# Softmax attention stepped by whole tiles, with unnormalised weights and the row sums folded on GpSimd

**Profiler page.** One profiled execution on the slowest core, in us unless ns is written; L12 is line 12 of the kernel. 1 busy time (PEld: TensorE's weight loads), 2 busy tenths in 40 slices (PEclk: granted clock), 3 DMA queues, 4 the chain that ended last, 5 costly groups with the idle time before them and its releaser, 6 DMA issues. The chain is left out here.

```text
span 2999.8 us, 39255 instructions
## 1 busy us (share of the span) xinstructions
PE 2369.5 (79%) x12748; PEld 1564.0 (52%) x12749; DVE 1289.8 (43%) x3034; ACT 1135.4 (38%) x4117; POOL 924.1 (31%) x910
## 2 busy tenths in 40 slices
PE   2899996983499949999899599998604899478797
PEld 1677773542255526766566366665202665237554
DVE  1566665662011136655222177776362010324443
ACT  0566671110133227778122176665101222024232
POOL 1566663333111125445000033333101232106500
PEclk9899997997699979999899799999656999785599
DMA  5000000001411120000000200000112333303101
GB/s 158 15 14 10 8 1 25 0 0 42 196 40 39 33 94 14 15 8 2 30 0 0 56 15 9 15 1 1 51 63 86 85 93 83 113 9 97 48 0 56
DMA packets 82761, 121.96 MB, mean 41 GB/s; under 512 B 12044, under 2 KB 66095, under 8 KB 79024
## 3 DMA queue, kind: packets, MB, share of 16 engines
q1 hardware_dynamic: 72768, 103.06, 10.6%
q0 software_dynamic: 9552, 16.95, 2.5%
q10 hardware_dynamic: 288, 0.00, 0.0%
HBM read 89.42 MB, written 31.48 MB: 40 GB/s over the span
## 5 line engine op out<-in xcount | busy, mean ns | idle before, releaser
L571 ACT ACTIVATE a_p<-a_s_ps,a_negm 128x128 f32<-128x128 f32 x1536 | 538.0, 386 | 0.3 <-DVE a_negm L434 0.3
L348 POOL TENSOR_TENSOR a_p<-a_p,a_rec 128x512 f32<-128x512 f32 x384 | 391.1, 1039 | 438.5 <-DVE a_rec L438 438.5
L571 ACT ACTIVATION_READ_ACCUMULATOR a_p<-a_s_ps,a_negm 128x1 f32 x1536 | 349.6, 228 | 0.0
L434 DVE TENSOR_REDUCE a_negm<-a_s_ps 128x4 f32<-128x512 f32 x384 | 253.0, 687 | 124.1 <-PE a_s_ps L696 119.7
L160 PE MATMUL f_h_ps<-f_xT,f_w 128*128 128x512 f32 x512 | 228.0, 604 | 10.1 <-DVE f_w2q L112 5.4
L612 PE MATMUL a_oy_ps<-a_pT,a_vp 128*32 128x128 f32 x3072 | 204.3, 276 | 27.6 <-DVE x_sb L511 27.6
L696 PE MATMUL a_s_ps<-a_kM,a_qT 32*128 32x256 f32 x1536 | 220.2, 404 | 2.7 <-ACT a_p L571 1.9
L707 PE MATMUL a_pT_ps<-c_ident,a_p 128*128 128x128 f32 x1536 | 206.1, 275 | 4.4 <-POOL a_p L348 4.1
L707 PEld LDWEIGHTS a_pT_ps<-c_ident,a_p 128*128 128x128 f32 x1536 | 177.1, 141 | 50.4 <-issue 25.9
L612 PEld LDWEIGHTS a_oy_ps<-a_pT,a_vp 128*32 128x32 f32 x3072 | 153.5, 109 | 63.1 <-DVE x_sb L511 37.5
L137 ACT ACTIVATE f_h<-f_h_ps,f_b 128x512 f32<-128x512 f32 (+1 forms) x128 | 87.9, 687 | 258.1 <-PE f_h_ps L160 258.1
(11 more groups left out here) (340 smaller groups left out, 4085.2 us busy)
## 6 DMA issues: line engine op xcount, KB each, us to landing
ce_w<-in_f_w SPq DMA_DIRECT2D x16, 1024.0 KB, 7.8
a_cT<-in_ctxT SPq DMA_DIRECT2D x16, 512.0 KB, 4.0
ga_nm<-neg_max_dram SPq DMA_DIRECT2D x64, 128.0 KB, 3.1
slot_rows<-pad SPq DMA_DIRECT2D x13, 387.0 KB, 11.2
ro_xs<-slot_rows SPq DMA_DIRECT2D x39, 129.0 KB, 2.0
rows_dram<-rows SPq DMA_DIRECT2D x4, 1056.0 KB, 12.0
x_sb<-in_x SPq DMA_DIRECT2D x4, 1024.0 KB, 11.5
ro_wg<-in_f_gate SPq DMA_DIRECT2D x1, 4096.0 KB, 12.7
```

The costliest lines, as they stand in the source:

```text
L348: G_.tensor_tensor(p[:, n % 3, k, :, :], p[:, n % 3, k, :, :], rec[:, n % 3, k, :].unsqueeze(2).to_broadcast([P, 4, S]), ALU.mult).then_in ...
L434: V.tensor_reduce(negm[:, n % 3, k, :], s_ps[:, i, :, :], AX.X, ALU.max, negate=True).then_inc(s["negm"], 1)
L571: e = nc.scalar.activation(p[:, n % 3, k, a, :], s_ps[:, 2 * h + k, a, :], ACT.Exp, bias=negm[:, n % 3, k, a:a + 1], accum_out=ssum[:, n % ...
```

**Old kernel.**

| | before |
|---|---|
| time, median of 3 (lowest to highest) | 3006.07 us (2997.58 to 3009.85) |
| the profiled execution, its own time | 3001.68 us |
| its span | 2999.8 us |
| mean granted TensorE clock | 0.887 |
| busy: PE / PEld / DVE / ACT / POOL | 2369.5 / 1564.0 / 1289.8 / 1135.4 / 924.1 us |
| first and last residual of the attention layers (L511) | 124.1 / 2089.3 us |

**Task.**

```
q = norm(x) @ Wq + bq ; k = ctx @ Wk + bk ; v = ctx @ Wv + bv       # layer 0 also rotates q and k
s = q @ k.T / 4                                                     # per head; layer 2 adds a relative bias and a mask
p = exp(s - max(s)) / sum(exp(s - max(s)))                          # over the keys
x = x + gate * ((p @ v) @ Wo + bo)
```

**Change tried.** A step is a whole tile. Scores of all 16 heads go to the four banks by four row groups in turn, and need all exponentials of the tile before to be done. The exponentials no longer accumulate sums; GpSimd adds halves of the weights three times (128 columns to 16) and VectorE reduces the rest. The weights are transposed unnormalised. The weighting goes over four column groups in turn. Reciprocals are widened by GpSimd, transposed by TensorE, and multiplied into the weighted values on the way to the output projection, which are first copied out by ScalarE. The order of the units changes with it. GpSimd's multiplication of the weights goes.

```diff
-        negm = sb("negm", [P, 3, 2, 4])
-        ssum = sb("ssum", [P, 3, 2, 4])
-        rec = sb("rec", [P, 3, 2, 4])
-        p = sb("p", [P, 3, 2, 4, S])
-        pT = sb("pT", [P, 2, 2, 4, P])
+        negm = sb("negm", [P, 2, 4, 4])
+        p = sb("p", [P, 2, 4, 4, S])
+        fold1 = sb("fold1", [P, 4, 4, S // 2])
+        fold2 = sb("fold2", [P, 4, 4, S // 4])
+        fold3 = sb("fold3", [P, 4, 4, S // 8])
+        ssum = sb("ssum", [P, H])
+        rec = sb("rec", [P, H])
+        wide = sb("wide", [P, H, HD])
+        pT = sb("pT", [P, 2, 4, 4, P])
+        o_sb = sb("o_sb", [P, KD, P])
...
+        rT_ps = y_ps.rearrange("p (j t) -> p j t", j=KD)
...
+            plan = (("x0", "x1", "p0", None), ("v0", "t0", "p1", None), ("v1", "t1", "p2", None), ("p3", "t2", None, "t3"))
+            order0 = ["v0", "v1", "x0", "x1", "p0", "p1", "t0", "p2", "t1", "p3", "t2", "t3"]
         else:
-            plan = (("k0",), ("k1",), ("v0",), ("v1",), ("x0",), ("x1",), ("q0",), ("q1",))
-        order = [u for group in plan for u in group]
...
-            def normalise(n):
-                pool.wait_ge(s["rec"], n + 1)
-                for k in range(2):
-                    G_.tensor_tensor(p[:, n % 3, k, :, :], p[:, n % 3, k, :, :],
-                                     rec[:, n % 3, k, :].unsqueeze(2).to_broadcast([P, 4, S]), ALU.mult).then_inc(s["pn"], 1)
+            def halve(u, h):
+                pool.wait_ge(s["prob"], 4 * u + 2 * h + 2)
+                if u:
+                    pool.wait_ge(s["fold2"], u)
+                two = slice(2 * h, 2 * h + 2)
+                G_.tensor_tensor(fold1[:, two, :, :], p[:, u % 2, two, :, 0:S // 2], p[:, u % 2, two, :, S // 2:S], ALU.add).then_inc(s["fold1"], 1)
+
+            def quarter(u):
+                pool.wait_ge(s["fold1"], 2 * u + 2)
+                if u:
+                    pool.wait_ge(s["fold3"], u)
+                G_.tensor_tensor(fold2[:, :, :, :], fold1[:, :, :, 0:S // 4], fold1[:, :, :, S // 4:S // 2], ALU.add).then_inc(s["fold2"], 1)
+                pool.wait_ge(s["fold2"], u + 1)
+                if u:
+                    pool.wait_ge(s["ssum"], u)
+                G_.tensor_tensor(fold3[:, :, :, :], fold2[:, :, :, 0:S // 8], fold2[:, :, :, S // 8:S // 4], ALU.add).then_inc(s["fold3"], 1)
+
+            def widen(u):
+                pool.wait_ge(s["rec"], u + 1)
+                if u:
+                    pool.wait_ge(s["rT_ps"], u)
+                G_.tensor_copy(wide[:, :, :], rec[:, :].unsqueeze(2).to_broadcast([P, H, HD])).then_inc(s["wide"], 1)
 
...
+            def shift(u, i):
+                dve.wait_ge(s["s_ps"], 4 * u + i + 1)
+                if rel is not None:
+                    pairs = s_ps[:, i, :, :].rearrange("p (j e) s -> p j (e s)", j=KD)
+                    V.scalar_tensor_tensor(out=pairs, in0=pairs, scalar=1.0, in1=rel_sb[:, :, :].rearrange("p (j i e) s -> p i j (e s)", j=KD, e=2)[:, i],
+                                           op0=ALU.mult, op1=ALU.add).then_inc(s["biased"], 1)
+                    dve.wait_ge(s["biased"], 4 * u + i + 1)
+                if u >= 2:
+                    dve.wait_ge(s["prob"], 4 * u + i - 7)
+                V.tensor_reduce(negm[:, u % 2, i, :], s_ps[:, i, :, :], AX.X, ALU.max, negate=True).then_inc(s["negm"], 1)
+
+            def sums(u):
+                dve.wait_ge(s["fold3"], u + 1)
+                if u:
+                    dve.wait_ge(s["rec"], u)
+                V.tensor_reduce(ssum[:, :].rearrange("p (j i e) -> p i j e", j=KD, e=2),
+                                fold3[:, :, :, :].rearrange("p i (j e) s -> p i j e s", j=KD), AX.X, ALU.add).then_inc(s["ssum"], 1)
+
+            def reciprocals(u):
+                dve.wait_ge(s["ssum"], u + 1)
+                if u:
+                    dve.wait_ge(s["wide"], u)
+                V.reciprocal(rec[:, :], ssum[:, :]).then_inc(s["rec"], 1)
+
+            def pT_out(u, i):
+                dve.wait_ge(s["pT_ps"], 4 * u + i + 1)
+                if u >= 2:
+                    dve.wait_ge(s["o_ps"], u - 1)
+                V.tensor_copy(pT[:, u % 2, i, :, :], pT_ps[:, i % 2, :, :]).then_inc(s["pT0"] if i % 2 == 0 else s["pT1"], 1)
+
+            def oT_out(t):
+                dve.wait_ge(s["o_sb"], t + 1)
+                if t:
+                    dve.wait_ge(s["y_ps"], t + yb)
+                V.tensor_tensor(oT[:, :, :], o_sb[:, :, :], rT_ps, ALU.mult).then_inc(s["oT"], 1)
+
+            def residual(t):
+                dve.wait_ge(s["y_ps"], t + 1 + yb)
+                if biases:
+                    dve.wait_ge(s["xb"], t + 1)
+                V.scalar_tensor_tensor(out=x[:, t, :], in0=y_ps, scalar=gate, in1=x[:, t, :],
+                                       op0=ALU.mult, op1=ALU.add).then_inc(s["x_new"], 1)
...
+            for u in range(FIRST, LAST):
+                ch, units = units_at(u)
+                live = 0 <= u < B
+                if live:
+                    shift(u, 0)
+                    shift(u, 1)
+                    shift(u, 2)
+                work(ch, units[0])
+                if live:
+                    shift(u, 3)
+                if 0 <= u - 2 < B:
+                    residual(u - 2)
+                if live and dve_turns(0):
+                    pT_out(u, 0)
+                work(ch, units[1])
+                if 0 <= u - 1 < B:
+                    sums(u - 1)
+                for t in norms_at(u):
+                    norm(t)
+                for t in stats_at(u):
+                    stats(t)
+                if 0 <= u - 1 < B:
+                    reciprocals(u - 1)
+                work(ch, units[2])
+                for t in stats_at(u):
+                    means(t)
+                work(ch, units[3])
+                if live and dve_turns(2):
+                    pT_out(u, 2)
+                if 0 <= u - 1 < B:
+                    oT_out(u - 1)
 
...
+            def o_out(t):
+                act.wait_ge(s["o_ps"], t + 1)
+                if t:
+                    act.wait_ge(s["oT"], t)
+                copy(o_sb[:, :, :], o_ps).then_inc(s["o_sb"], 1)
+
+            def exponents(u, i):
+                act.wait_ge(s["negm"], 4 * u + i + 1)
+                if u >= 2:
+                    act.wait_ge(s["pT_ps"], 4 * u + i - 7)
+                    act.wait_ge(s["fold1"], 2 * u + i // 2 - 3)
+                for a in range(4):
+                    e = nc.scalar.activation(p[:, u % 2, i, a, :], s_ps[:, i, a, :], ACT.Exp, bias=negm[:, u % 2, i, a:a + 1])
+                e.then_inc(s["prob"], 1)
...
+                pT_out(u - 1, 2)
+                pT_out(u - 1, 3)
+                if live:
+                    exponents(u, 0)
+                work(ch, units[0])
+                if live:
+                    exponents(u, 1)
+                work(ch, units[1])
+                if live:
+                    exponents(u, 2)
+                pT_out(u, 0)
+                pT_out(u, 1)
+                if live:
+                    exponents(u, 3)
+                work(ch, units[2])
+                work(ch, units[3])
+                if 0 <= u - 1 < B:
+                    o_out(u - 1)
 
         @block.tensor
         def _(pe):
@@ -613,10 +694,11 @@
...
+            def masked(u):
+                if u == 0:
+                    pe.wait_ge(s["madd"], 2)
+                else:
+                    pe.wait_ge(s["prob"], 4 * u)
+                for i in range(4):
+                    nc.tensor.matmul(s_ps[:, i, :, :], ident_b[:, :], madd[:, u:u + 1, :].to_broadcast([P, 4, S]), start=True, stop=False)
+
+            def scores(u):
+                ch, cols = u // CT, slice(u % CT * P, (u % CT + 1) * P)
+                if u:
+                    pe.wait_ge(s["prob"], 4 * u)
+                if rope:
+                    pe.wait_ge(s["turned_dve"], u + 1)
+                elif u % CT == 0:
                     pe.wait_ge(s["q_act"], KD * ch + KD)
                     pe.wait_ge(s["k_dve"], KD * ch + KD)
-                if h == 0 and rope:
-                    pe.wait_ge(s["turned_dve"], t + 1)
-                if rel is not None:
-                    if n == 0:
-                        pe.wait_ge(s["madd"], 2)
-                    for k in range(2):
-                        nc.tensor.matmul(s_ps[:, 2 * h + k, :, :], ident_b[:, :], madd[:, t:t + 1, :].to_broadcast([P, 4, S]), start=True, stop=False)
                 for j in range(KD):
-                    for k in range(2):
-                        i = 2 * h + k
+                    for i in range(4):
                         rows = slice(HP * i, HP * i + HP)
                         last = nc.tensor.matmul(s_ps[:, i, 2 * j:2 * j + 2, :], qT[rows, ch % 2, j, cols], kM[rows, ch % 2, j, :, cols],
                                                 start=(rel is None), stop=(rel is None or j == KD - 1))
                         if j == KD - 1:
                             last.then_inc(s["s_ps"], 1)
 
...
-            def p_turn(n):
```

(182 more changed lines are left out.)

30 lines of the change are left out of this document (2 added, 28 removed).

**Estimate beforehand.** The prediction took TensorE to bound the attention layers. Savings of 4.0 us over the three layers x 32 tiles made 128 us, less about 8 for filling and draining: 120 us, so 2885 us, range 2800 to 2965.

**Effect.** Faster: a run takes 1.1% less time than it did.

The changed kernel took 2972.87 us (median of 4 runs, 2965.67 to 2975.18) against 3006.23 before in the same runs: 0.9889 of it, 95% interval 0.9862 to 0.9916. It is 33 us faster, where 120 were forecast, and the time lies just outside the stated range of 2800 to 2965 us. The profiled execution took 2975.18 us with a span of 2973.4 and a mean granted clock of 0.879.

The account below looks back on a forecast made before the run.

Parts of the forecast that it names:

- TensorE bounds the attention layers before: All three attention layers: TensorE sets the time, busy for 270.04 of 280 us, 323.00 of 340 and 327.48 of 380.
- The time of a tile before, 12.7 us in layer 0: Layer 0 before the change: a tile takes about 12.7 us by instruction counts, 2575 / 86 = 29.9 tiles in 380 us.
- Scores and weighting go from 4.1 to 2.4 us a tile: TensorE, each tile: four groups in turn need about 1.2 us for each pair of halves, so 4.1 us becomes 2.4.
- The chain of scores, maxima and exponentials is 7 to 8 us in layer 1, below TensorE's work: Single set of score banks: scores, maxima, sixteen exponentials, next scores take 7 to 8 us in layer 1, about 10.3 in layer 2.
- 1.3 us less a tile in each layer: Tile times: layer 1 from 10.2 to about 8.9 us, layer 2 11.8 to 10.5, layer 0 12.7 to about 11.3.
- Layer 0: stalls on the rotation remain: Layer 0: its stalls on the rotation stay and GpSimd gets longer, so a tile still takes about 11.3 us.
- The accumulators and the normalising pass lie beside the path: ScalarE's accumulator reads and GpSimd's normalising pass, 349.6 us in all, go, but mostly beside the path.
- The slower end: Weight loads of four groups don't overlap, scores wait for all exponentials, each tile stalls about 1 us: 3100 us; slower 0.07.

**Why the prediction was wrong.**

The main cause of the measured outcome: the change took about 1.6 us of TensorE's work off each tile, but in much of the three layers TensorE's work no longer set the time. Closed loops of waits through several engines did, from one tile's scores to the next tile's. They show bare in the steps at a layer's end, which have no projections of later tiles to fill them (the times below are from one tile's residual to the next's):

- In layer 1 such a step took 8.60 us against 7.31 before, though TensorE's work in it fell from 7.30 to 5.71. The output projection, the residual, the row sum, its reciprocal and the weighting stand one behind another in the engines' fixed orders, and the next scores behind them. Making the scores in two bursts, 1.06 us more of TensorE work, left it at 8.59 us. Using the groups in pairs again, 0.46 us more of weighting, made it 9.08.
- In layer 2 it took 10.46 us against 9.56. The masks for the next scores go into the same four banks and wait for all exponentials; moving the row sums earlier left it at 10.47.

In steps with projections TensorE's work still set part of the time: with the scores in two bursts in all three layers, the kernel grew by about 47 us, of the 102 that this put on TensorE.

Step by step:

- **TensorE bounds the attention layers before.** Right for layers 0 and 1: TensorE was 96% busy (270.04 of 280 us) in layer 1, and in a step without projections it worked for 7.30 of 7.31 us. In layer 2 it worked for 8.51 of 9.56 us of such a step, so there something else already took part.
- **The time of a tile before, 12.7 us in layer 0.** Wrong. It was worked out from a window that ran to 500 us, 44 us past the layer's last residual at 455.5, and 26.0 of its 52.5 us of idle TensorE lie behind that residual. A tile with its projections took 11.65 us. After the change it took 11.16, near the 11.3 that were forecast, but by luck: the start was 1.0 us too high and the saving 0.9 too large.
- **Scores and weighting go from 4.1 to 2.4 us a tile.** The mechanism held, the size was better: 2.09 (1.08 + 1.01), and 0.36 back for the transposed reciprocals, where 0.27 were assumed. The Trainium skill, "TensorEngine Tiling (Array Packing)", section "Theoretical Speedup", gives up to 4 times for a dimension of 32. By that rule a burst over four groups takes no longer than one over two with half the matmuls; the traces agree, 16 score instructions in 1.08 us against 8 in 1.06. With only the turn of the groups undone the scores stayed at 1.09 us and the weighting took 1.47 instead of 1.01, so for the scores the gain is the whole-tile burst, not the turn.
- **The chain of scores, maxima and exponentials is 7 to 8 us in layer 1, below TensorE's work.** This step failed. That chain by itself was sized well: with the scores moved ahead of the weighting, so that they wait for the exponentials alone, a step without projections took 7.47 us. But it wasn't the longest. The forecast left out what stands in the engines' orders between the first exponentials and the next scores: the output projection ahead of the residual, the residual ahead of an eviction, that ahead of the row sum, and reciprocal, widening, transposes and weighting behind it. This loop took 8.60 us, and 8.03 with the row sums moved ahead of the residual. The forecast also compared its chain with one average of TensorE's work, 8.9 us, while that work was 5.71 us in a step without projections and 7.52 to 9.12 with them; those took 8.80 to 10.62. In layer 2 the estimate of 10.3 was near: 10.46 us without projections, 10.95 with them.
- **1.3 us less a tile in each layer.** (1.4 in layer 0.) Mis-sized, by the step before. In the first 24 intervals between residuals 0.49, 0.94 and 0.61 us were saved in layers 0, 1 and 2: 48.9 us where 24 tiles at 4.0 make 96. The forecast took the same saving for all 32 tiles and 8 us for filling and draining; the last seven intervals instead lost 8.2, 5.5 and 3.3 us, and the start of the layers 3.6. At a layer's end few or no projections fill the loop, and draining is a whole tile longer.
- **Layer 0: stalls on the rotation remain.** Right in kind: that layer won 2.6 us in all. Between 130 and 350 us TensorE waited 10.6 us for GpSimd's rotated rows and 8.3 for VectorE's keys, and about 4.7 us went to a lower clock (below).
- **The accumulators and the normalising pass lie beside the path.** Only half right for the accumulators: with one added back to every exponential the kernel took 3041.62 us, about 76 us more than without, of the 134 that this put on ScalarE. A step with projections grew by 0.5 us in layer 1 and, at full clock, by 0.9 in layer 2. What the normalising pass was worth by itself no run shows.
- **The slower end (weight loads of the four groups don't overlap, TensorE saves nothing).** Did not happen: a whole tile's scores took 1.08 us, as half a tile's did.

That loops and not the limit of an engine held the kernel back is shown by a variant of nothing but order: with layer 1's scores ahead of its weighting and layer 2's row sums ahead of the residual the kernel took 2949.78 us, 0.9843 of before, and layers 1 and 2 took 331.4 and 392.4 us instead of 342.2 and 401.9. Neither move is good everywhere: made in all three layers, the first gave 3011.6 us and the second 3000.37.

What stays open: how much of layer 0's small gain is lost by the order of the three projections in its fourth step (12.98 us, the longest at full clock) and how much by GpSimd's load; this wasn't tried. What a second set of score banks would win wasn't tried either; 7.47 us in layer 1 and 10.46 in layer 2 are what the loops through one set took.

**What to carry to other kernels.**

When a change takes work off the bounding engine, write down the longest closed loop of waits, with everything that stands in each engine's fixed order between its members, and compare it with what is left of the engine's work. A buffer that loses its second half can make such a loop, and an operation that only stands in front of another in an engine's order can make a longer one. Compare step by step and not by the average of a stage. Steps without filler work, at the ends of a stage, show the loop bare: read them first, and make sure that a window used for a time per tile ends before the stage does.

**What the runs showed of the hardware.**

**The clock fell in some steps once TensorE was emptier.** Before the change the granted clock was 1.00 in every step of the three layers. After it, it was 0.75, 0.86 and 0.87 in three steps of layer 0 and below 1.00 in the last step of each layer. Two steps of layer 0 of the same kind (windows of the kernel after: stretch, length, busy us (instructions) of PE, PEld, DVE, ACT and POOL, granted clock, share and GB/s of the DMA engines):

```profile
135.80:149.28 13.48, 9.97 (x83) 7.13 (x81) 8.22 (x17) 7.58 (x24) 8.56 (x9) 0.75 0.09 31
...
229.50:240.45 10.95, 7.03 (x83) 5.24 (x82) 8.10 (x17) 7.57 (x24) 8.42 (x9) 1.00 0.09 33
```

The step with the same 83 matmul instructions took 13.48 us where the granted clock was 0.75 on average (between its levels of 1.2 and 2.4 GHz) and 10.95 where it was 1.00 (2.4 GHz); TensorE was busy for 9.97 and 7.03 us. The Trainium skill, "TensorE: Matmul & The Clock Gate", section "What's actually happening", says that the gate follows how busy the engine has lately been. The traces agree in direction: the clock fell only where TensorE had idle time, though three later steps of this kind, which took 10.94 to 10.96 us, kept 1.00. With the row sums moved ahead of the residual, layer 0 was 34 us longer, and the clock was 0.74 to 0.93 in most of its steps. So an order that makes TensorE wait can cost twice, once for the wait and once for the clock.

**Score matmuls of different row groups overlap without being alternated.** Sixteen score instructions took 1.09 us where they alternated between two groups and then between the other two, and 1.08 in turns of four, while 8 in one burst took 1.06. The column groups of the weighting did need the turn of four: 1.01 us against 1.47.
